# Copying part of the experts' weights to bf16 in DRAM during the attention stages of a two-layer hybrid block

**Profiler page.** The page is one execution under the profiler, slowest core; times in us unless marked ns, Lnnn a source line. Parts: engine busy times, 40 slices in busy tenths (PEclk is TensorE's granted clock), DMA queues, the critical chain, the costliest instruction groups (busy, mean ns, idle before and its releaser), DMA issues.

```text
span 3162.0 us, 57455 instructions; the slowest of 8 cores (3110.1 to 3162.0 us)
## 1 busy us (share of the span) xinstructions
PE 2856.2 (90%) x21692; PEld 1879.9 (59%) x21692; DVE 822.8 (26%) x1319; ACT 1035.4 (33%) x1464; POOL 825.3 (26%) x925
## 2 busy tenths in 40 slices
PE   7998639999999999896998999949999999999997
PEld 4543237658667576583444555528667676676774
DVE  6415821102111011111875433232111111111110
ACT  5323622121221222121776678822221211212211
POOL 0002541122221312221556232232222312222220
PEclk9999869999999999998999999969999999999999
DMA  8345749899999999998114222439699999999994
GB/s 185 60 94 120 181 90 175 130 153 149 168 153 165 164 149 168 154 169 163 41 34 84 68 65 59 85 96 166 108 160 150 164 158 157 163 147 160 152 167 80
DMA packets 139554, 415.20 MB, mean 131 GB/s; under 512 B 33856, under 2 KB 34240, under 8 KB 139024
## 3 DMA queue, kind: packets, MB, share of 16 engines
q0 software_dynamic: 103376, 342.48, 66.8%
q1 hardware_dynamic: 35808, 67.32, 7.7%
HBM read 634.29 MB, written 67.83 MB: 222 GB/s over the span
## 4 chain that ended last, share of the span: by engine, by line
PE 71%; DMA 7%; DVE 6%; issue 6%; ACT 4%; another core or an unknown queue 3%; POOL 1%; DVEq 0%; SPq 0%; ACTq 0%; POOLq 0%
PE P L1184 33%; PE P L1115 19%; PE P L1638 4%; DMA xspill<-pf 3%; PE P L1613 2%; PE P L598 2%; PE P L622 2%; PE P L567 2%; PE P L1669 1%; ACT pbf L1850 1%; DVE pf L1921 1%; DMA pbf<-W 1%; DVE pf L1922 1%; PE P L1089 1%
## 5 line engine op out<-in xcount | busy, mean ns | idle before, releaser
L1184 PE MATMUL P<-pbf 128*128 128x280 bf16 (+2 forms) x10752 | 1233.5, 277 | 64.5 <-issue 54.3
L1184 PEld LDWEIGHTS P<-pbf 128*128 128x128 bf16 x10752 | 1049.1, 98 | 249.1 <-issue 90.0
L1260 DVE SCALAR_TENSOR_TENSOR pf<-P,b_sb,pf 128x560 bf16<-128x560 f32 x352 | 281.4, 800 | 1723.5 <-ACT pf L1237 1712.5
L1115 PE MATMUL P<-pbf,pf 128*128 128x512 bf16 (+2 forms) x3168 | 668.5, 381 | 6.8 <-DMA pbf<-W 6.7
L1237 ACT ACTIVATE pf<-P,b_sb 128x560 f32<-128x560 f32 x352 | 255.5, 727 | 1042.4 <-PE P L1184 932.8
L1115 PEld LDWEIGHTS P<-pbf,pf 128*128 128x128 bf16 (+2 forms) x3168 | 284.6, 98 | 372.4 <-issue 56.2
L1000 POOL DMA_DIRECT2D pbf<-W x528 | 297.5, 796 | 319.6 <-PE P L1184 287.0
L1850 ACT ACTIVATE pbf<-P 128x1024 bf16<-128x1024 f32 (+1 forms) x320 | 270.7, 901 | 84.0 <-PE P L1613 44.0
L1216 ACT ACTIVATE pf<-P,pf 128x1024 f32<-128x1024 f32 x64 | 71.3, 1113 | 529.2 <-PE P L1115 529.2
L1019 POOL DMA_INDIRECT pbf<-nspill,pf x80 | 76.7, 959 | 573.0 <-DMA pf<-slots 552.7
L1638 PE MATMUL P<-pf,pbf 128*128 128x129 bf16 x2176 | 184.4, 223 | 6.1 <-DVE pf L2023 4.2
(11 more groups left out here) (230 smaller groups left out, 2077.8 us busy)
## 6 DMA issues: line engine op xcount, KB each, us to landing
pbf<-W POOLq DMA_DIRECT2D x496, 512.0 KB, 28.6
pf<-xspill SPq DMA_DIRECT2D x32, 512.0 KB, 4.4
pbf<-x SPq DMA_DIRECT2D x16, 512.0 KB, 5.8
pf<-x SPq DMA_DIRECT2D x16, 512.0 KB, 15.1
pbf<-W POOLq DMA_DIRECT2D x32, 256.0 KB, 31.2
y<-pf SPq DMA_DIRECT2D x16, 512.0 KB, 3.8
xspill<-pf SPq DMA_DIRECT2D x12, 512.0 KB
nspill<-pf SPq DMA_DIRECT2D x16, 256.0 KB
```

Source lines behind the costliest of these rows:

```text
L1115: m = e.matmul(bank[lo:lo + rows, h * 512:h * 512 + 512], self.hT[0:k, hk * CAP + tt * 128:hk * CAP + tt * 128 + rows], w3[0:k, h * 512:h ...
L1184: m = e.matmul(bank[:, h * 512:h * 512 + hi - lo], weights[:, w * 1024 + dk * 128:w * 1024 + dk * 128 + 128], self.xT[:, dk * CAP + lo:dk ...
L1260: e.scalar_tensor_tensor(self.hT[0:rows, hk * CAP:(hk + 1) * CAP].rearrange("p (h t) -> p h t", h=2), bank[0:rows], self.b12_sb[0:rows, c: ...
```

**Starting point.**

| what | value |
|---|---|
| time, median of 3 runs | 3149.28 us (3147.23 to 3149.31) |
| profiled execution, its own time | 3163.63 us |
| its span, slowest core (core 4) | 3162.0 us |
| spans of the cores, die 0 / die 1 (median) | 3115.9 / 3159.7 us |
| busy: PE, ACT, POOL, DVE | 90%, 33%, 26%, 26% |
| software DMA queue | 342.48 MB, 66.8% of 16 engines' span |
| HBM read / written | 634.29 / 67.83 MB |
| load of a weight unit, issue to landing (median) | 28.6 us |

**Reference program.**

```python
# per batch element: x is 2048 x 1024
x = x + linear_attention(layernorm(x))        # q, k, v, out projections 1024 x 1024, then layernorm
x = x + ffn(layernorm(x))
x = x + differential_attention(layernorm(x))  # causal, 8 heads x 2 maps, rotary, RMS norm
x = x + ffn(layernorm(x))                     # the same weights again

def ffn(x):                                   # 8 experts, top 2, hidden 2730
    logits = x @ Wr + br
    top_w, top_idx = top_k(logits, 2); top_w = softmax(top_w)
    gate = sum(one_hot(top_idx) * top_w)
    for e in range(8):
        h = (x @ W1[e] + b1[e]) * silu(x @ W2[e] + b2[e])
        out = out + gate[..., e] * (h @ W3[e] + b3[e])
    return out
```

**Modification.** Two internal DRAM tensors hold bf16 copies of weight units. In the first attention GpSimd issues 33 transfers from DRAM to DRAM that cast every eighth unit (number 4, 12, ...), paced by the TensorE semaphores of the K projection (`a_kmm`), of the context products (`a_gmm`, `a_cmm`). In the second attention it issues 120 more (from unit 24 on, four of eight): three a tile in the projections, then one to four for each head unit of the causal attention. The expert layers load a unit from its copy where there is one by then (33 units in layer 0, 153 in layer 1), without a cast. GpSimd waits for all copies so far (`f_copied`) once in the first attention, at its tile 1 of the output stage, and at the start of each expert layer.

```diff
+COPIED = (tuple(range(4, NEXP * UNITS, 8)), tuple(j for j in range(RING, NEXP * UNITS) if j % 8 in (0, 2, 5, 6)))
@@ Kernel.__init__
+        dt["W12h"] = nc.dram_tensor("W12h", [NEXP, NHK, 128, 2048], BF16, kind="Internal").ap()
+        dt["W3h"] = nc.dram_tensor("W3h", [NEXP, NHK // 2, 128, 2048], BF16, kind="Internal").ap()
@@ a_pool
         e.dma_start(out=dt["slots"][:], in_=dt["slot_init"][:]).then_inc(s("f_slot0"), 16)
+        for k, j in enumerate(COPIED[0]):
+            if k < 8:
+                e.wait_ge(s("a_kmm"), 2 * k + 2)
+            elif k < 20:
+                e.wait_ge(s("a_gmm"), (k - 8) * 4 // 3 + 1)
+            else:
+                e.wait_ge(s("a_cmm"), min(k - 19, 16))
+            self.f_copy(e, j)
...
+            if t == 1:
+                self.f_copied(e, 0)
             if 1 <= t <= len(EARLY[0]):
                 self.f_unit(e, 0, next(early))
@@ f_unit
-        src = dt["W12"][ex, i] if i < NHK else dt["W3"][ex, i - NHK]
+        w12, w3 = ("W12h", "W3h") if j in COPIED[0] + COPIED[1][0:f * len(COPIED[1])] else ("W12", "W3")
+        src = dt[w12][ex, i] if i < NHK else dt[w3][ex, i - NHK]
@@ new
+    def f_copy(self, e, j):
+        dt, (ex, i) = self.dt, divmod(j, UNITS)
+        src, dst = (dt["W12"][ex, i], dt["W12h"][ex, i]) if i < NHK else (dt["W3"][ex, i - NHK], dt["W3h"][ex, i - NHK])
+        width = 1024 if i in (NHK - 1, UNITS - 1) else 2048
+        e.dma_start(out=dst[:, 0:width], in_=src[:, 0:width]).then_inc(self.s("f_cp"), 16)
+
+    def f_copied(self, e, f):
+        e.wait_ge(self.s("f_cp"), 16 * (len(COPIED[0]) + f * len(COPIED[1])))
@@ f_pool
         self.f_gather(e, f, 0)
+        self.f_copied(e, f)
@@ b_pool, projections, tile t
             e.tensor_tensor(self.aq[:], self.aq[:], self.bq[:], ALU.add).then_inc(s("b_qadd"), 1)
+            for j in COPIED[1][3 * t:3 * t + 3]:
+                self.f_copy(e, j)
@@ b_pool, causal attention
             self.b_pool_unit(g, qt, hp, m_)
+            u = hp * 2 + m_
+            first, n = 48 + (0, 8, 24, 48)[qt] + (1, 2, 3, 4)[qt] * u, (1, 2, 3, 4)[qt]
+            for j in COPIED[1][first:first + n]:
+                self.f_copy(e, j)
```

**Estimate beforehand.** It took TensorE and DMA as nearly balanced in the expert layers, so only TensorE's waits could be won back: 39 us, less 7 and 8 us charged in the attentions, net 24 us, giving 3125 us (3085 to 3160).

**After the run.** Change in run time: +5.0%.

The kernel became slower: 3299.55 us (median of 10 runs, 3292.13 to 3371.3) against 3149.29 us, a ratio of 1.0505 with a 95% interval of 1.0463 to 1.0547. Some executions of either kernel run longer with a lower clock on one die, which makes the upper ends wide; the ratio leaves them out.

A forecast was written before the change was run, and what follows sets the result against it.

The forecast's parts named there:

- 14 + 25 = 39 us: Expert layers: TensorE wins back 14 of 27 us waited in the first and 25 of 30 us in the second.
- "issue" and weight waits: Expert layers: TensorE's waits, 20.1 + 6.7 us and 30.0 us; "issue" ones put down, without proof, to late weights or instructions.
- 120 x 3.2 = 386 us: Second attention: DMA time of the 120 copies, claimed to fit into the stage's idle DMA share.
- The 3.2 us: DMA time of one 512 KB cast unit, at 163 GB/s and share 1.00; used as each copy's price in the attentions.
- 8 us for the second attention: Second attention: charge because three copies a tile fill the first 160 us and GpSimd issues them between its adds.
- lag by about 20 us and cost 7 us: First attention: 33 copies, 106 us in some 160 half-free us, finish late; GpSimd waits before the output tiles.
- strongest way to the other side: Both attentions: copies crowd out reloads and spills and hold GpSimd up, 25 us each; 3180 us; slower given 0.20.

**Why the prediction was wrong: the second attention had no room for the copies.**

The main cause: the 120 copies of the second attention kept its DMA engines busy from end to end (share 0.94 against 0.29), and the attention's own rows, which share those engines, waited. That stage went from 636.5 to 786.1 us (medians over the cores), 149.6 of the 151 us by which the median core's span grew. With these copies left out and only the first 33 made, the stage took 635.2 us; with the same 120 transfers issued but 16 of 2048 columns in each, 638.2 us; with 60 of the 120, 645.8 us.

The points of the prediction, one by one:

- It held that the expert layers can give back only what TensorE waits for late weights, and summed 14 + 25 = 39 us. The sum came out: the two layers became 18.8 and 17.9 us shorter, and with the copies made but not loaded they were 18 and 20 us longer than in the control (the changed kernel without a loop that never runs) on the same four cores. So loading the copies causes the gain. The split did not come out, and the reason holds in part: TensorE's idle time in the layers fell by 11 and 15 us, the "issue" and weight waits that the prediction counted by 9 and 15 (medians over the cores), and the rest is shorter busy time of the same products. That the sum fits so well is partly luck. The second layer's gain hardly needs the 120 copies: with 33 copied units it took 999.8 us, with 153 it took 993.5, though the DMA share fell further (0.65 on the slowest core against 0.84).
- It held that 120 x 3.2 = 386 us of DMA time fit into the idle share of the second attention. This is the step that failed. The 3.2 us, read from loads that cast into SBUF, is right for a copy that runs alone: 3.0 us on the traced core. In the second attention the software queue's packets took 78.7% of 820 us = 645 us against 13.3% of 650 us = 86 us before, for 76.20 − 13.64 = 62.6 MB more, which is 119 units: 4.7 us a unit, as long as these packets are in flight with all others. With half of the copies it was (43.7% of 663 us − 86 us) / 59 units = 3.5 us. The stage's own transfers took 0.29 x 639 = 185 us. 185 + 120 x 4.7 = 749 us do not fit into 639; 185 + 60 x 3.5 = 395 us do, which fits that half of the copies cost 10.6 us and all of them 143 us. The 4.7 us was read in the stage that the copies had filled, so this sum describes the loss and could not have forecast it. At the prediction's own price 386 + 185 = 571 us do fit into 639, and still the rows waited: a sum of DMA time was taken for proof that nobody waits. In the projections alone that price left little slack: 48 copies x 3.2 = 154 us and the projections' own 0.16 x 197 = 32 us (share of 1492 to 1689 us) are 186 of the 197 us that they took, and they became 38 us longer.
- It charged 8 us for the second attention, for GpSimd's issue time. The wrong term: 120 issues cost 3 us with the bytes taken out (638.2 against 635.2 us), which is too little to tell from nothing. The term that was left out is the latency of the attention's other transfers: row loads of 512 KB went from 4.4 to 24.8 us, row stores of 256 KB from 2.5 to 35.0 us, and the loads of the output projection's weights, behind copies in GpSimd's own queue, from 10.6 to 33.0 us. TensorE, waiting more, was also granted a lower clock (0.86 against 0.94 of full speed, 2.4 GHz, in the mean of the stage), and the same products kept it busy 587 us in place of 553; with the bytes taken out of the 120 transfers both were back (0.94 and 556 us), so the lower clock came with the waits.
- It held that in the first attention the copies lag by about 20 us and cost 7 us. Mis-sized: the last copy landed some 84 us after its issue, and the stage became 38 us longer. The trace suggests GpSimd's wait of 49.5 us for the copies as the reason, and that reading was wrong: without that wait the first expert layer started at 496.0 us against 487.3 in the control. Row loads and stores then waited by themselves (39.8 and 30.8 us on one core). That the 33 transfers delay the rows fits both runs; it was not isolated with tiny transfers, as it was in the second attention.
- Its strongest way to the other side was that copies crowd out reloads and spills, 25 us in each attention. The right mechanism, taken for the less likely one and six times too small where it mattered.

On how the queues share engines: the Trainium skill, "DMA: Bandwidth & Descriptors", section "Issuing engines are not separate DMA queues", says that transfers issued by any engine run on the same 16 DMA engines and interleave. This trace agrees: SyncE's queue moved the same 30.43 MB and its loads took 24.8 us in place of 4.4. The same page of the Trainium skill, section "Queues, rings and completion order", says that an engine takes turns between queues a packet at a time. An estimate by that rule and the rows: a copy is about 42 packets of 12 KB (5050 more packets for 62.6 MB), each 4.7 x 16 / 42 = 1.8 us; a 512 KB load goes in 2 KB packets (30.43 MB in 14656), 16 on each engine, so it would wait about 16 x 1.8 = 29 us. The measured 24.8 us is of that size; no run here tests the rule itself.

Open: whether the copies are held by the DMA engines or by DRAM, which they read and write. A share near 1.0 with packets that take 3.0 to 4.7 us a unit, depending on what else runs, fits both, and no run separates them; that copies alone on their core's queues took 4.2 and 4.3 us a unit on cores 4 and 5, against 2.8 to 3.1 on the other six (125 to 160 us), suggests that a core's own queues are not all of it. Nor does a run separate the two things that make a copied unit cheaper to load, the missing cast and half the bytes to read.

**What to carry to other kernels.**

Idle DMA time in a stage is not free room: work out the price of the added transfer from a stretch with the same source, destination and cast and with other transfers beside it, add what the stage moves itself, do so for each part of the stage, and allow for latency as well as for bandwidth: here a sum of 571 us in 639 still cost 150 us. A transfer that prefetches for later should be so thin that the row transfers beside it still land nearly as before; with half of these copies they did (6.1 us in place of 4.4, at a share of 0.57), with all of them they did not (24.8 us, at 0.94). Where a wait in the trace looks like the cause, ask what would be waited for next if it were gone.

**What the runs showed of the hardware that was not expected.**

- A cast copy from DRAM to DRAM, with nothing else on its core's queues but the next copy, took 3.0 us of the 16 engines a unit (2.62 MB at 37.2% of 40 us), no more than the 3.2 us of the cast load from DRAM to SBUF at 163 GB/s and a share of 1.00.
- The time that a copy's packets took grew with what else was in flight: 3.0 us a unit alone, 3.5 us at a mean share of 0.57, 4.5 us beside rows at 0.99 in the first attention, 4.7 us at 0.94 in the second: a price read at one load does not hold at another.
- Row transfers in 2 KB packets on one queue went from 4.4 to 24.8 us to landing beside copies on another queue, while the time their own queue's packets took hardly changed (15.6% of 650 us and 13.2% of 820 us).
